# An attention block with routed experts: f16 expert inputs, fused f32 weights, and a new order of every queue

## The chip, the cores and the metric

The kernel runs on one core of one Trainium2 chip. The metric is the device time of one execution in microseconds, the median over runs. The profile shows one execution more, with its own time.

## What is computed

The reference takes x of 4 x 1024 rows of 128 and adds to it an attention and a mixture of experts, both on the normalised rows. Cut to what matters:

```python
xn = (x - mean(x)) / sqrt(var(x) + 1e-5)              # over the last axis
# attention, one head, 4 batches of 1024 rows
qkv = mix(xn, weight_qkv)   # column bands: 0..31 and 96..127 in fp16, 32..95 in fp32
q, k, v = split(qkv); q = q / sqrt(128)
y = softmax(q @ k.T) @ v
attn = y @ out_w.T + out_b
# experts: 8, each row goes to its 2 best, at most 256 rows an expert
top_vals, top_ids = top_k(xn @ router_w.T + router_b, 2)
gates = softmax(top_vals)
for e in range(8):
    tok = the rows that chose e
    a = xn[tok] @ W[e]; b = xn[tok] @ V[e]            # 128 -> 256
    ffn[tok] += ((a * b * sigmoid(b)) @ W_out[e]) * gates
out = x + attn + ffn
```

## The kernel before, in words

**Tiles and rounds.** The 4096 rows are 32 tiles of 128 rows (`NT`), eight groups of four tiles (`NG`). A group is a round g of attention: 512 queries against the 1024 keys of their batch, b = g // 2, in eight key blocks k of 128 rows (`KB`).

**Weights.** The query and key weights are fused into one matrix (`fused`, first half), and value and output weights into another (second half), so that scores are the fused query times the turned normalised rows `xT`, and the weighted values are already the output. The fusing starts from f16 pairs, a high part (HI) and the rest (LO), made on ScalarE and GpSimd (`weights_up`, `weights_low`, `weights_band`, `out_weights_up`, `out_weights_low`), turned and multiplied on TensorE.

**A round** has these steps, each a helper that is called by name from every engine's queue:

- T g: four normalised tiles are turned by TensorE; ScalarE copies the high f16 part into `xT`, VectorE the rest (`turned_high`, `turned_low`).
- Q g: the fused query in three f16 products (`queries`, `query_high`, `query_low`). V g: the values (`values`, `value_high`, `value_low`).
- `max_scores(g, t)`: TensorE writes a tile's 1024 f16 scores into psX, and VectorE takes the negative row maximum (L492). `max_columns` puts the four maxima as f16 pairs into `max_cols` (L499, L501). `masked_query` on TensorE makes, in psX, the query masked to the fp32 band and, through four more matmuls, the maxima in its first two rows, over all 128 output rows; ScalarE copies it to `qq` (L317). The product of `qq` with the low part of `xT`, whose first two rows hold constants, so takes the maximum off the scores.
- `scores(g, k)`: three f16 matmuls of 512 columns into one of three banks of psS.
- `exps(g, k)`: ScalarE writes exp as f16 into `pp` (L331), and a second time in f32, to psS (L338) or `pf` (L336). `low_of` subtracts one from the other on VectorE (L507, from psS) or GpSimd (L754, from `pf`, which has three buffers). `POOL_KB` says which blocks are GpSimd's. In `F32_ROUNDS` (0 and 1) the probabilities are kept in f32 instead (L329), with one exponential and no subtraction, and the values too (`v32`).
- `weigh_values(g, s)`: a tile's weighted values in psO, 24 f16 matmuls or 8 f32 ones. VectorE takes the reciprocal of the sum (L514) and scales the bank into `attn` (L523), which frees psO for the next tile; the last round also adds the reloaded sums there (L520).

**The experts.** R g is the router (`router`, `router_scores`). When all eight are in, VectorE picks two experts per row and builds gates, masks and counts (units C, L; `best_logits` to `row_read`). GpSimd turns the counts into lists (`slot_lists`), gathers 16 blocks of 128 rows from DRAM by indirect DMA (L777), and later adds the 16 results to `x_experts`, which starts as a copy of x (`scatter`, L788; each expert waits for the one before). On TensorE X p turns gathered rows, B e and A e multiply them with the two input weights in f32 (`branch`: two f32 matmuls of 256 columns), Y e is the output product. ScalarE applies tanh and scales Y (`tanh_of`, `y_out`, L375), VectorE does `gate_of` and `hidden_of`. When all scatters have landed, SyncE reloads the sums into `x_sb`; GpSimd adds them to `attn` for the first seven groups (`add_sums`, L795) and SyncE writes the output.

**The order.** Each engine runs one hand-written list of these calls, from first to last. Units T, R, Q, V, C, L, X, B, A, Y take the two banks of psM in turn by the list `UNITS`, and wait there for the release of the unit two places before. Semaphores count the steps between the engines. Normalised groups come from VectorE (group 0) and GpSimd (the others).

## Time and profile before

| What | us |
|---|---|
| Median of 3 runs | 191.32 (189.84 to 191.41) |
| The profiled execution | 190.94 |
| Its span, first to last instruction | 189.2 |
| TensorE matmuls busy in it | 160.3 |
| VectorE busy | 130.7 |
| GpSimd busy | 106.4 |
| ScalarE busy | 94.9 |
| Mean granted TensorE clock | 0.972 of full speed |

Times in the profile are from the start of the span. Busy time counts an instruction while it runs; instructions of one engine can overlap a little, so the distance of two starts is at times shorter than a duration. In the chain of waits a name like "PE psS L817 x3" is a stretch of three matmuls into psS that were issued through the helper in line 817. PE is TensorE, DVE VectorE, ACT ScalarE, POOL GpSimd, SP SyncE.

### The profile page before, as it was taken

What the parts mean: (1) busy time and instruction counts of PE and PEld (TensorE: products, weight loads), DVE (VectorE), ACT (ScalarE), POOL (GpSimd) and SP (SyncE); (2) the same over time, 40 slices, a digit from 0 to 9 for tenths busy, and PEclk for the clock granted to TensorE, in tenths of its full rate; (3) what the DMA queues carried; (4) which work ended last, traced back from release to release, by engine and by line L of the source; (5) the groups of instructions that cost most, each with busy time, mean ns of one, the idle gap of its engine ahead of it and who ended that gap; (6) DMA issues with size and microseconds to landing.
All of it is one profiled execution on the core that took longest, in us unless ns stands there. A gap on an engine that the chain in (4) does not pass through costs nothing.

```text
span 189.2 us, 3884 instructions
## 1 busy us (share of the span) xinstructions
PE 160.3 (85%) x1426; PEld 115.7 (61%) x1426; DVE 130.7 (69%) x341; ACT 94.9 (50%) x184; POOL 106.4 (56%) x156
## 2 busy tenths in 40 slices
PE   0063775999999999679999999589999999899984
PEld 0042333456487878347889776276689668577774
DVE  7895778669996777539586778267783797854542
ACT  3132323237747361493585473077943846769700
POOL 7799996120040077842626687827751584758940
PEclk9999998599999999999999999969999999999999
DMA  5999915910003001200303111202030311389551
GB/s 149 286 328 331 284 26 167 498 31 0 3 5 23 7 0 45 61 16 0 28 3 28 14 17 44 62 15 26 3 31 2 28 17 16 28 243 283 163 162 42
DMA packets 27234, 16.63 MB, mean 88 GB/s; under 512 B 5536, under 2 KB 26400, under 8 KB 27168
## 3 DMA queue, kind: packets, MB, share of 16 engines
q1 hardware_dynamic: 23680, 13.90, 26.3%
q0 software_dynamic: 2816, 2.16, 8.9%
q10 hardware_dynamic: 720, 0.34, 0.9%
q8 instruction: 11, 0.18, 0.3%
q14 instruction: 7, 0.06, 0.1%
HBM read 11.02 MB, written 7.60 MB: 98 GB/s over the span
## 4 chain that ended last, share of the span: by engine, by line
PE 78%; DVE 6%; issue 6%; POOL 4%; DMA 2%; ACT 1%; ACTq 1%; POOLq 0%
PE psO L817 24%; PE psS L817 23%; PE psM L817 17%; PE psX L817 11%; DMA rw_in<-in_router_wT 2%; DVE neg_max L492 2%; POOL rstd L717 2%; PE psM L851 2%; PE psM L919 1%; DVE max_cols L499 1%; DVE stats L431 1%; POOL xn L725 1%; POOL pp L677 0%; DVE xT L463 0%; DVE pp L507 0%
## 5 line engine op out<-in xcount | busy, mean ns | idle before, releaser
L331 ACT ACTIVATE pp<-psS 128x512 f16<-128x512 f32 x48 | 28.9, 602 | 26.3 <-PE psS L817 15.3
L492 DVE TENSOR_REDUCE neg_max<-psX 128x1 f32<-128x1024 f32 x30 | 36.5, 1218 | 6.5 <-PE psX L817 6.4
L817 PE MATMUL psS<-qT,xT 128*128 128x512 f16 x128 | 39.1, 388 | 0.2 <-issue 0.2
L754 POOL TENSOR_TENSOR pp<-pf,pp 128x512 f16<-128x512 f32 x18 | 23.1, 1281 | 28.6 <-ACT pf L336 28.6
L817 PE MATMUL psO<-vp,pp 128*128 128x129 f16 x528 | 34.5, 222 | 3.9 <-issue 3.0
L817 PEld LDWEIGHTS psO<-vp,pp 128*128 128x128 f16 x528 | 32.1, 98 | 8.1 <-issue 5.0
L788 POOL DMA_INDIRECT x_experts<-y_sb,to_row x16 | 25.0, 1565 | 18.7 <-ACT y_sb L375 10.5
L507 DVE TENSOR_TENSOR pp<-psS,pp 128x512 f16<-128x512 f32 x30 | 20.4, 687 | 11.7 <-ACT psS L338 11.2
L817 PE MATMUL psS<-qq,xT 128*128 128x512 f16 x64 | 24.8, 387 | 0.0
L777 POOL DMA_INDIRECT xg<-xn_gates,from_row x16 | 16.6, 1040 | 5.4 <-issue 4.4
L851 PE MATMUL psM<-ident,xn 128*128 128x128 f32 x32 | 6.9, 355 | 14.7 <-DVE xn L441 9.8
L817 PE MATMUL psX<-xT,qT 128*128 128x512 f16 x60 | 19.2, 404 | 0.1
L817 PEld LDWEIGHTS psS<-qT,xT 128*128 128x128 f16 x128 | 12.0, 100 | 11.7 <-issue 1.5
L514 DVE RECIPROCAL inv_sum<-psO 128x1 f32<-128x1 f32 x30 | 5.0, 166 | 20.5 <-PE psO L817 16.8
L338 ACT ACTIVATE psS<-psS 128x512 f32<-128x512 f32 x30 | 18.2, 606 | 0.0
L817 PE MATMUL psM<-xgT,wv 128*128 128x256 f32 x64 | 15.8, 382 | 1.1 <-issue 1.1
L817 PEld LDWEIGHTS psO<-v,pp 128*128 128x128 f32 x128 | 15.3, 191 | 0.9 <-DVE xn L523 0.2
L817 PE MATMUL psO<-v,pp 128*128 128x129 f32 x128 | 15.8, 276 | 0.0
L851 PEld LDWEIGHTS psM<-ident,xn 128*128 128x128 f32 x32 | 4.7, 180 | 17.3 <-DVE xn L441 9.8
L329 ACT ACTIVATE pp<-psS 128x512 f32<-128x512 f32 x16 | 9.4, 597 | 10.2 <-PE psS L817 9.9
L817 PEld LDWEIGHTS psM<-xgT,wv 128*128 128x128 f32 x64 | 11.8, 190 | 3.9 <-issue 1.8
L725 POOL TENSOR_SCALAR xn<-x_sb,neg_mean,rstd 128x128 f32<-128x128 f32 x28 | 12.1, 450 | 0.0
(160 smaller groups left out, 260.0 us busy)
## 6 DMA issues: line engine op xcount, KB each, us to landing
x_sb<-in_x SPq DMA_DIRECT2D x8, 256.0 KB, 5.9
xn_gates<-xn SPq DMA_DIRECT2D x4, 512.0 KB, 5.4
x_sb<-x_experts SPq DMA_DIRECT2D x8, 256.0 KB, 5.1
out<-xn SPq DMA_DIRECT2D x7, 256.0 KB, 2.5
wv<-in_w_in SPq DMA_DIRECT2D x1, 1024.0 KB, 8.3
wv<-in_v_in SPq DMA_DIRECT2D x1, 1024.0 KB, 10.3
xg<-xn_gates,from_row POOLq DMA_INDIRECT x16
x_experts<-y_sb,to_row POOLq DMA_INDIRECT x16
```

The costliest lines, as they stand in the source:

```text
L329: act.activation(pp32[:, g % 2, k, :], s, ACT.Exp, scale=1.0 / S_SCALE).then_inc(exp_f32, 1)
L331: act.activation(pp[:, g % 2, HI, k, :], s, ACT.Exp, scale=1.0 / S_SCALE)
L338: act.activation(s, s, ACT.Exp, scale=1.0 / S_SCALE).then_inc(exp_f32, 1)
L492: dve.tensor_reduce(neg_max[:, g % 2, t:t + 1], max_banks(g, t).rearrange("p a c -> p (a c)"), AX, ALU.max, negate=True).then_inc(max_s, 1)
L507: dve.tensor_tensor(pp[:, g % 2, LO, k, :], psS[:, n % 3, :], pp[:, g % 2, HI, k, :], ALU.subtract).then_inc(low_dve, 1)
L514: dve.reciprocal(inv_sum[:, t % 2:t % 2 + 1], sums[:, D:D + 1]).then_inc(inv_s, 1)
L725: ins = pool.tensor_scalar(xn[:, t, :], x_sb[:, t, :], neg_mean[:, t:t + 1], rstd[:, t:t + 1], ALU.add, ALU.mult)
L754: pool.tensor_tensor(pp[:, g % 2, LO, k, :], pf[:, u % 3, :], pp[:, g % 2, HI, k, :], ALU.subtract).then_inc(low_pool, 1)
L777: pool.indirect_dma_start(xg[:, k, :], None, xg_dram[:, :], bass.IndirectOffsetOnAxis(ap=from_row[:, k:k + 1], axis=0), bounds_check=N - 1 ...
L788: pool.indirect_dma_start(sum_dram[:, :], bass.IndirectOffsetOnAxis(ap=to_row[:, k:k + 1], axis=0), y_sb[:, k, :], None, bounds_check=N + ...
L817: return pe.matmul(o, a, b, start=first, stop=last)
L851: ins = pe.transpose(bank[:, t * P:(t + 1) * P], xn[:, g * G + t, :], ident[:])
```

## The change

- *Weights.* The f16 pairs of the attention weights go. The fp16 bands are rounded in place (ScalarE and GpSimd), three f32 turns and one f32 product per half follow, and the halves are made ready each by itself (new unit F, `fuse_queries`, `fuse_values`).
- *First two groups.* Their normalisation is halved between VectorE and ScalarE, with a square root on ScalarE and a reciprocal on VectorE in place of GpSimd's power. ScalarE loads a second table for it (`exp_table`).
- *Maxima.* `max_cols` has two columns, and TensorE writes two rows (`max_rows`). The masked query is now a ScalarE copy of the query, scaled by the band (`query_band`).
- *Probabilities.* `F32_ROUNDS` is empty: all rounds have two exponentials and a subtraction. GpSimd's blocks differ by round: 5, 6, 5, 2, 2, 2, 3 and 3 of eight.
- *Scaling.* In the first seven groups ScalarE scales the bank, after VectorE's reciprocal (`scale_out`, `inverse_sum`). The last group stays on VectorE (`finish`).
- *Experts.* Input weights become f16 pairs, times 64, in the memory of `x_sb` after its rows are normalised: ScalarE copies twice per expert (`expert_weights_high`), GpSimd subtracts (`expert_weights_low`). Gathered rows become f16 pairs (`rows_turned` on ScalarE, `rows_low` on VectorE). `branch` is six f16 matmuls of 256 columns.
- *Order.* `UNITS` and all four engine lists are new. Queries and routers come earlier, GpSimd's gathers stand in a row, all eight lists L before the first X, and the last expert output stands later among the scores.

The diff, cut:

```diff
-F32_ROUNDS = (0, 1)
-POOL_KB = (0, 3, 6)
-DVE_NORM = (0,)
-POOL_NORM = tuple(g for g in range(8) if g not in DVE_NORM)
+F32_ROUNDS = ()
+POOL_KB = ((0, 2, 3, 5, 6), (0, 1, 3, 4, 5, 7), (0, 2, 3, 5, 6), (1, 5), (1, 5), (1, 5), (0, 3, 6), (0, 3, 6))
+DVE_NORM = ((0, 0), (1, 0))
+ACT_NORM = ((0, 1), (1, 1))
+POOL_NORM = tuple((g, h) for g in range(8) for h in range(2) if (g, h) not in DVE_NORM + ACT_NORM)
...
+        w_hl = x_sb[:].rearrange("p n d -> p (n d)").bitcast(F16).rearrange("p (e s c) -> p e s c", e=E, s=2)
+        xgT = sb("xgT", [P, 2, 2, 2 * CAP], F16)
-        max_cols = sb("max_cols", [P, G, P], F16)
+        max_cols = sb("max_cols", [P, G, 2], F16)
...
         @block.scalar
-            def masked_query(g):
-                act.wait_ge(qq_ps, g + 1)
-                act.activation(qq[:, g % 2, :], psX[:, 0, :], ACT.Copy).then_inc(qq_s, 1)
+            def query_band(g):
+                act.wait_ge(q_hi, g + 1)
+                if g >= 2:
+                    act.wait_ge(s_ps, (g - 1) * KB)
+                act.activation(qq[:, g % 2, :], qT[:, HI, cols(g)], ACT.Copy, scale=mid[:, 0:1]).then_inc(qq_mid, 1)
+            def max_rows(g):
+                act.wait_ge(rows_ps, g + 1)
+                act.wait_ge(qq_mid, g + 1)
+                act.activation(qq[0:2, g % 2, :], psX[0:2, 0, :], ACT.Copy).then_inc(qq_s, 1)
+            def expert_weights_high(e):
+                act.wait_ge(w_in_s, 32)
+                for h in range(2):
+                    normalised(act, e, h)
+                act.activation(w_hl[:, e, HI, :], wv[:, e, :], ACT.Copy, scale=W_SCALE).then_inc(w_hi, 1)
+                act.activation(wv[:, e, :], wv[:, e, :], ACT.Copy, scale=W_SCALE).then_inc(w_up, 1)
+            def scale_out(g, s):
+                t = g * G + s
+                act.wait_ge(inv_s, t + 1)
+                if s == 0:
+                    act.wait_ge(xg_out[g // 2], 16)
+                act.activation(attn[:, t, :], sum_bank(t)[:, 0:D], ACT.Copy, scale=inv_sum[:, t % 2:t % 2 + 1]
+                               ).then_inc(o_act, 1)
...
+            fused_high(1); fused_high(0); exp_table(); turned_high(0)
+            normalise(1, 1); turned_high(1); query_high(0); turned_high(2); query_band(0); query_high(1)
+            query_band(1); expert_weights_high(0); expert_weights_high(1); turned_high(3)
+            expert_weights_high(2); expert_weights_high(3); expert_weights_high(4); expert_weights_high(5)
...
+            max_rows(7); scale_out(5, 3); exps(7, 0); exps(7, 1); scale_out(6, 0); exps(7, 2); exps(7, 3)
+            scale_out(6, 1); exps(7, 4); exps(7, 5); scale_out(6, 2); exps(7, 6); exps(7, 7); scale_out(6, 3)
         @block.vector
+            def rows_low(p):
+                dve.wait_ge(xgT_hi, p + 1)
+                dve.tensor_tensor(xgT[:, p % 2, LO, :], psM[:, BANK["X", p], :], xgT[:, p % 2, HI, :],
+                                  ALU.subtract).then_inc(xgT_lo, 1)
...
         @block.gpsimd
+            def expert_weights_low(e):
+                pool.wait_ge(w_hi, e + 1)
+                pool.wait_ge(w_up, e + 1)
+                pool.tensor_tensor(w_hl[:, e, LO, :], wv[:, e, :], w_hl[:, e, HI, :], ALU.subtract).then_inc(w_lo, 1)
...
+            low_of(0, 0); low_of(0, 2); low_of(0, 3); one_rows(5); low_of(0, 5); low_of(0, 6); normalise(6, 1)
+            normalise(7, 0); normalise(7, 1); expert_weights_low(3); low_of(1, 0); low_of(1, 1)
+            expert_weights_low(4); one_rows(6); low_of(1, 3); low_of(1, 4); one_rows(7); expert_weights_low(5)
+            low_of(1, 5); expert_weights_low(6); low_of(1, 7); expert_weights_low(7); gates_of_tokens()
...
+            scatter(10); scatter(11); low_of(6, 0); scatter(12); scatter(13); low_of(6, 3); low_of(6, 6)
+            scatter(14); scatter(15); low_of(7, 0); low_of(7, 3); add_sums(0); add_sums(1); low_of(7, 6)
+            add_sums(2); add_sums(3); add_sums(4); add_sums(5); add_sums(6)
         @block.tensor
             def branch(e, bank, off):
+                x_hi, x_lo = (xgT[:, e // 2 % 2, h, e % 2 * CAP:(e % 2 + 1) * CAP] for h in (HI, LO))
                 for c in range(HB):
-                    ins = mm(bank[:, c * CAP:(c + 1) * CAP], wv[:, e, off + c * P:off + (c + 1) * P],
-                             xgT[:, e // 2 % 2, e % 2, :], True, True)
+                    o = bank[:, c * CAP:(c + 1) * CAP]
+                    wh, wl = (w_hl[:, e, h, off + c * P:off + (c + 1) * P] for h in (HI, LO))
+                    mm(o, wh, x_hi, True, False)
+                    mm(o, wh, x_lo, False, False)
+                    ins = mm(o, wl, x_hi, False, True)
-            def masked_query(g):
+            def max_rows(g):
                 pe.wait_ge(max_lo, g + 1)
-                pe.wait_ge(consts, 2)
-                mm(psX[:, 0, :], ident_mid[:], qT[:, HI, cols(g)], True, False)
                 for t in range(G):
-                    ins = mm(psX[:, 0, t * P:(t + 1) * P], max_cols[:, t, :], ident16[:], False, t == G - 1)
-                ins.then_inc(qq_ps, 1)
+                    ins = mm(psX[0:2, 0, t * P:(t + 1) * P], max_cols[:, t, :], ident16[:], True, True)
+                ins.then_inc(rows_ps, 1)
...
+                mm(psO[:, 0:D], wT[:, 0:D], wT[:, D:2 * D], True, True).then_inc(fused_ps[0], 1)
+            turn_weights(); fuse_queries(); unit("F", 0); unit("T", 0); unit("T", 1); unit("R", 0)
+            unit("R", 1); queries(0); unit("T", 2); queries(1); max_scores(0, 0); max_scores(0, 1)
+            unit("T", 3); unit("R", 2); max_scores(0, 2); max_scores(0, 3); unit("R", 3); max_rows(0)
+            unit("T", 4); scores(0, 0); max_scores(1, 0); unit("T", 5); scores(0, 1); scores(0, 2)
...
+            max_scores(2, 1); unit("T", 6); scores(1, 2); scores(1, 3); max_scores(2, 2); unit("T", 7)
+            unit("R", 6); scores(1, 4); max_scores(2, 3); weigh_values(0, 0); unit("R", 7); scores(1, 5)
...
+            scores(6, 0); scores(6, 1); unit("Y", 7); max_scores(7, 2); weigh_values(5, 0); scores(6, 2)
+            scores(6, 3); scores(6, 4); max_scores(7, 3); weigh_values(5, 1); scores(6, 5); scores(6, 6)
+            weigh_values(5, 2); scores(6, 7); max_rows(7); weigh_values(5, 3); scores(7, 0); scores(7, 1)
+            weigh_values(6, 0); scores(7, 2); scores(7, 3); weigh_values(6, 1); scores(7, 4); scores(7, 5)
+            weigh_values(6, 2); scores(7, 6); scores(7, 7); weigh_values(6, 3); weigh_values(7, 0)
+            weigh_values(7, 1); weigh_values(7, 2); weigh_values(7, 3)
```

## Rows read from the trace of the kernel before

**Rows 1.** The page, busy us, share of the span and instructions

```profile
PE 160.3 (85%) x1426; PEld 115.7 (61%) x1426; DVE 130.7 (69%) x341; ACT 94.9 (50%) x184; POOL 106.4 (56%) x156
```

**Rows 2.** The chain of waits, startup: start us, us, what

```profile
20.12 1.46 PE psS L817 x3
...
35.01 1.28 PE psS L817 x3
```

**Rows 3.** The chain of waits, dense part and end

```profile
52.36 1.78 PE psO L817 x16
...
61.27 0.44 PE psX L817 x5
...
120.91 2.57 issue
...
139.97 1.73 PE psM L817 x8
...
151.46 0.43 PE psX L817 x2
...
154.94 0.89 PE psM L817 x8
...
167.22 1.29 PE psS L817 x6
...
168.52 1.37 PE psO L817 x24
...
180.99 1.53 PE psO L817 x24
```

**Rows 4.** The table of stretches: width, busy (instructions) by engine, clock, DMA share, GB/s

```profile
40.00:50.00 10.00, 9.88 (x88) 5.53 (x88) 8.95 (x21) 6.57 (x13) 0.97 (x4) 1.00 0.06 14
...
120.00:130.00 10.00, 7.43 (x51) 5.42 (x49) 4.35 (x11) 5.54 (x11) 5.67 (x6) 0.83 0.13 30
```

**Rows 5.** The timeline of ScalarE near the end: start us, us, instruction

```profile
170.95 0.60 ACT L331 ACTIVATE pp<-psS 128x512 f16<-128x512 f32 x1
171.43 0.62 ACT L338 ACTIVATE psS<-psS 128x512 f32<-128x512 f32 x1
```

**Rows 6.** Groups by line and shape: busy us, mean ns, idle before

```profile
L788 POOL DMA_INDIRECT x_experts<-y_sb,to_row x16 | 25.0, 1565 | 18.7 <-ACT y_sb L375 10.5 <-DMA x_experts<-y_sb,to_row 5.3 <-issue 2.8
...
L754 POOL TENSOR_TENSOR pp<-pf,pp 128x512 f16<-128x512 f32 x18 | 23.1, 1281 | 28.6 <-ACT pf L336 28.6
...
L523 DVE TENSOR_SCALAR xn<-psO,inv_sum 128x128 f32<-128x128 f32 x28 | 9.8, 351 | 1.5
...
L375 ACT ACTIVATE y_sb<-psM,xg 128x128 f32<-128x128 f32 x16 | 5.0, 363 | 4.2 <-PE psM L817 4.2
...
L298 ACT ACT_TABLE_LOAD x1 | 1.3, 1283 | 3.2 <-issue 3.2
...
L380 ACT ACTIVATE pp<-pp 128x384 f16<-128x384 f32 x1 | 0.5, 522 | 0.0
```

**Rows 7.** The timeline of VectorE: start us, us, instruction

```profile
5.11 0.87 DVE L431 BATCH_NORM_STATS2 stats<-x_sb 128x6 f32<-128x128 f32 x4 [0.23 <-DMA x_sb<-in_x]
...
24.61 1.23 DVE L492 TENSOR_REDUCE neg_max<-psX 128x1 f32<-128x1024 f32 x1 [0.81 <-PE psX L817]
...
25.75 1.22 DVE L492 TENSOR_REDUCE neg_max<-psS 128x1 f32<-128x1024 f32 x1
...
159.60 1.91 DVE L499 TENSOR_SCALAR max_cols<-neg_max 128x4 f16<-128x4 f32 x1
...
162.76 0.68 DVE L475 SCALAR_TENSOR_TENSOR vp<-psM,vp 128x512 f16<-128x512 f32 x1
...
163.35 0.68 DVE L507 TENSOR_TENSOR pp<-psS,pp 128x512 f16<-128x512 f32 x1
```

**Rows 8.** The reload of the sums into x_sb: duration ns, first and last start, landing

```profile
L278 SPq DMA_DIRECT2D x_sb<-x_experts x8: 365/598/1405, 164.9 to 169.9; - x8
...
DMA to landing us min/median/max: 2.6/5.1/5.4
```

More of the change, by code:

```diff
@@ L59, in pool_lows, with f32_before @@
     return sum(1 for k in range(n) if pool_has(k))
+def f32_before(g):
+    return sum(1 for r in F32_ROUNDS if r < g)
 def block_kernel(nc, x, w_qkv, out_wT, out_b, router_wT, router_b, w_in, v_in, w_out, out):
@@ L121, in block_kernel @@
         owT_in = early[:, 3 * D:4 * D]
-        w_hl, wT = (early[:, c * D:(c + 3) * D].bitcast(F16).rearrange("p (s c) -> p s c", s=2) for c in (4, 7))
-        qkv_up, owT_up = early[:, 10 * D:13 * D], early[:, 13 * D:14 * D]
+        wT = early[:, 4 * D:7 * D]
+        w_f16 = early[:, 7 * D:10 * D].bitcast(F16)[:, 0:3 * D]
         wv = sb("wv", [P, E, 2 * H])
@@ L243, in query_bank, with fused_bank, normalised, half @@
             return (psS[:, 2, :], psO[:])[g] if g < 2 else psM[:, BANK["Q", g], :]
+        def fused_bank(c):
+            return psO[:] if c == 0 else psM[:, BANK["F", 0], :]
         def sum_bank(t):
             return psX[:, 1, :] if t in (NT - 3, NT - 1) else psO[:]
+        def normalised(engine, g, h):
+            if (g, h) in DVE_NORM:
+                engine.wait_ge(xn_dve, DVE_NORM.index((g, h)) + 1)
+            elif (g, h) in ACT_NORM:
+                engine.wait_ge(xn_act, ACT_NORM.index((g, h)) + 1)
+            else:
+                engine.wait_ge(xn_pool, POOL_NORM.index((g, h)) + 1)
+        def half(g, h):
+            return range(g * G + 2 * h, g * G + 2 * h + 2)
+        def summed(engine, t):
+            if t < FUSED_G * G:
+                engine.wait_ge(o_act, t + 1)
+            else:
+                engine.wait_ge(o_dve, t + 1 - FUSED_G * G)
         def max_banks(g, t):
@@ L844, in turn @@
             def turn(g, bank):
-                if g in DVE_NORM:
-                    pe.wait_ge(xn_dve, DVE_NORM.index(g) + 1)
-                else:
-                    pe.wait_ge(xn_pool, POOL_NORM.index(g) + 1)
                 pe.wait_ge(consts_i, 6)
-                for t in range(G):
-                    ins = pe.transpose(bank[:, t * P:(t + 1) * P], xn[:, g * G + t, :], ident[:])
+                for h in range(2):
+                    normalised(pe, g, h)
+                    for t in half(g, h):
+                        ins = pe.transpose(bank[:, (t - g * G) * P:(t - g * G + 1) * P], xn[:, t, :], ident[:])
                 ins.then_inc(t_ps, 1)
             def router(g, bank):
-                pe.wait_ge(small_lo, 3)
+                pe.wait_ge(rw_lo, 1)
                 pe.wait_ge(xT_lo, g + 1)
@@ L954, in unit @@
                     values(i, bank)
+                elif kind == "F":
+                    fuse_values(bank)
                 elif kind == "C":
@@ new lines, in _ @@
+            weigh_values(0, 2); queries(7); scores(2, 0); max_scores(3, 0); weigh_values(0, 3); scores(2, 1)
+            scores(2, 2); scores(2, 3); unit("C", 0); weigh_values(1, 0); unit("C", 1); unit("V", 3)
+            max_scores(3, 1); unit("V", 4); scores(2, 4); scores(2, 5); scores(2, 6); max_scores(3, 2)
+            weigh_values(1, 1); unit("L", 0); unit("L", 1); max_scores(3, 3); weigh_values(1, 2); scores(2, 7)
+            unit("L", 2); max_rows(3); weigh_values(1, 3); unit("L", 3); max_scores(4, 0); unit("L", 4)
```

450 lines of the change are left out of this document (218 added, 232 removed), and 14 rows, old and new, of the table UNITS.

## The prediction

> **What bounds the kernel now.** I read the page's busy line first, then the chain of waits in order of time, then the table of stretches, then single prices. The busy line has TensorE at 160.3 of 189.2 us, VectorE at 130.7, GpSimd at 106.4, ScalarE at 94.9 [rows 1]. The chain shows three parts. In the startup TensorE waits for others: the first query matmul starts only at 20.12, after the fused weights, and round 0's first scores at about 35 [rows 2]. From the first weighing of values at 52.36 on, the chain is nearly all TensorE, unit after unit back to back [rows 3]. The end follows the last weighing by some 2.5 us (reciprocal, scaling, output DMA). So a change counts in two ways: how early the dense part starts, and how much TensorE work is in it.
>
> Prices of TensorE units come from the chain [rows 3]: two f16 score blocks 1.29 (0.645 each), an f16 weighing tile 1.37, an f32 one 1.78, a pair of row-maximum matmuls 0.43, a masked query with its maxima 0.44, two f32 expert branches 1.73, an expert output 0.89. From 52.36 to the end of the span are 136.8 us. By the order in the code, what runs in them is 51 score blocks (32.9), 22 maximum pairs (9.5), 8 f32 and 24 f16 tiles (14.2 + 32.9), 6 masked queries (2.6), 16 branches (13.8), 8 outputs (7.1), and queries, values, counts, lists and turned rows (some 10.7, mostly four queries and six value units at a score block's price): 123.7. The other 13.1 us are loss: single gaps, of which the longest is 2.57 at 120.91 [rows 3], a stretch around it at a granted clock of 0.83 [rows 4], and the tail.
>
> **The change, part by part.** *No round multiplies f32 probabilities:* 8 tiles go from 1.78 to 1.37, 3.3 us off TensorE. *f16 expert inputs:* a branch becomes 6 f16 matmuls of 256 columns, 1536 columns, as many as a score block's three of 512; so 0.65 in place of 0.865, 16 times: 3.4 us. Bounds: 0.54 if the two chunks overlap, 0.86 if the six weight loads hold them up; I take 0.65, by the score block, the nearest row. *Two-row maxima:* the 512-column masked query goes, four 128-column matmuls stay, half of 0.44: six times 0.22 in the dense part, 1.3 us. The rest of the dense part's decrease is work moved ahead of it: two maximum pairs, a query and a value unit (router unit 7 moves the other way).
>
> The new dense part is 51 score blocks (32.9), 20 pairs (8.6), 32 tiles (43.8), 6 row units (1.3), 16 branches (10.4), 8 outputs (7.1) and 9.7 of the rest: 113.8 us.
>
> *What pays for it.* Rounds 0 and 1 now need a second exponential each (16 more) and a subtraction: 5 on VectorE, 11 on GpSimd. Two exponentials start 0.48 apart on ScalarE [rows 5], so 16 cost 7.8. GpSimd's subtraction is 1.28 by the mean of its line [rows 6]; its total goes from 18 to 28, and 8 subtractions for the expert weights are of the same shape: 18 x 1.28 = 23 us more. The weight preparation that goes and four fewer normalised tiles give back some 7, so GpSimd rises from 106 to about 122. VectorE gives up 28 scalings of 0.35 (9.8 us) [rows 6] and takes on 6 subtractions, two value and four row residuals at 0.59 each, the distance of two starts [rows 7]: 7.1. ScalarE gets the 28 scalings at the price of y_sb's, 0.36 (10 us), 16 weight copies (128x384 is 0.52, so by size between 0.5 and 0.75 for 128x512; I take 0.6: 9.6), 8 banded query copies (4.8), and a second table load of 1.28 [rows 6]. It ends near 127. None passes TensorE's total, so where they matter is local.
>
> *Startup.* The fused weights needed a chain of GpSimd steps; now one f32 product per half, after three f32 turns. VectorE begins its statistics at 5.11 [rows 7] in both. Its new queue up to the low half of the fused query weights is five statistics groups (0.87 each), three moment groups, two halves of a normalisation, two turned residuals and small pieces: some 10 us with the waits for ScalarE, so the first query runs at 16 to 17 in place of 20.1. The four maxima of round 0 then have one turned residual among them in place of two: first maximum near 21 (24.61 now [rows 7]), the fourth done near 27, row maxima 28. ScalarE is near it: after the second query it has six expert-weight pairs (7.2) and a turn before the row maxima, done at 29 to 30. So the first scores come at 29.5 in place of 34.8 to 35.0. Bounds 27.5 (VectorE alone) and 32 (ScalarE at 0.75 a copy).
>
> From there to the first weighing TensorE has 18.8 us: 13 score blocks, 8 pairs, T5 to T7, R4 to R6, three queries, three values, one row unit. VectorE has more: 8 maxima, 1.14 apart [rows 7] (9.1), 15 half-rate pieces at 0.59 (8.9), the last statistics and router rows (3.5), 21.5 in all, starting at about 28.5. GpSimd has the last normalisations, five subtractions of round 0 and three of expert weights, done at 43 by its prices, so it is covered; if it slips by over 7 us it takes over. First weighing at 50.5; bounds 48.3 (TensorE alone) and 54.5 (VectorE with 0.2 us of wait per piece).
>
> *Moved steps.* Scaling on ScalarE makes the hand-over of the single sum bank longer: matmul, reciprocal on VectorE, then a scaling queued behind exponentials on ScalarE, then the next tile on TensorE. In the last rounds two score blocks (1.29) cover it; behind one exponential pair the hand-over is 0.2 + 0.97 + 0.36, about 1.5, so 0.2 may show there. I cost it at nothing, with up to 0.5 per tile as the upper end, the slower rival below. Per 2.66 us of such a cycle ScalarE has four exponentials and a scaling, 2.3: it holds. The wait in front of a scaling also holds ScalarE's exponentials queued behind it, and through them the score banks.
>
> *Tail.* On GpSimd the last two scatters now stand behind the subtraction of round 6, block 6. Now the reload of the sums is first issued at 164.9, 10.0 us after the last expert output at 154.94, and lands by about 175.3 [rows 3, 8]; its last piece is needed when the last round's first tile ends, at 182.5 [rows 3]. In the new order block (6,6) comes 6.9 us of TensorE after that output, its exponentials and subtraction 2.3 more, two scatters of 1.57 follow [rows 6], and with an estimated 2 us for the gaps and their landing the reload starts some 14.5 after the output. From that output the end is also 3 us nearer, so the slack of 7 us is gone: 0 to 2.5 us lost; I take 1.3. SP's output stores queue behind that reload.
>
> *The shared port.* Column maxima are copied by a VectorE tensor_scalar that takes 0.17 as a rule, yet 1.91 at 159.60 [rows 7] while GpSimd was scattering and subtracting. So a meeting costs VectorE up to 1.7 us. Before, the routing chain on VectorE ran with GpSimd nearly idle (0.97 us busy from 40 to 50 [rows 4]); now expert-weight subtractions run beside it. One meeting more, half of it reaching TensorE: 0.9. None more is 0, five at half are 4.3.
>
> The Trainium skill ("SBUF — State Buffer", section "Who interferes with whom") says that VectorE and GpSimd share one pair of ports under an exclusive lock, and that VectorE is blocked for a whole GpSimd instruction where its own has two SBUF inputs or runs in a two-port mode. The row of 1.91 agrees with a block of that kind, though one row is no rule. By the rule alone all routing steps with two SBUF inputs would be exposed; that is the port rival.
>
> **The sum.** 50.5 + 113.8 + 13.1 (the loss, taken over as it is) + 1.3 + 0.9 = 179.6 us of span. The profiled execution took 190.94 with a span of 189.2, so 1.7 lie around it: 181.3, and I say 181. That execution is 0.4 under the median shown, which I leave in the range.
>
> **Rivals.** (1) *It flows better:* the loss is gaps of one particular order; if the 2.57 at 120.91, the slow clock after it and half of the rest don't recur, the time is 175. For: no engine comes near TensorE's total. Against: ScalarE and GpSimd are fuller than before.
> (2) *The port:* ten routing and slot steps on VectorE meet GpSimd's subtractions and wait about half of 1.28 each, 6 us, with TensorE behind it: 187. For: the 1.91, and a VectorE that is busy 8.95 of 10 us there already [rows 4]. Against: GpSimd was also at work during other column maxima, which passed.
> (3) *Branches not cheaper, or startup only half as good:* 16 x 0.2 or some 3 us later: 184 to 185.
> (4) *Slower, the hand-over of the sum bank:* 28 times the scaling on ScalarE comes late, behind two exponential pairs or waiting for its reciprocal behind a maximum (1.14). At 0.5 us shown per tile it is 14 us: 195. It decides the sign from 0.36 per tile on, 10 us in all. Against: in most of the order one to three units lie between tiles; today TensorE waits for VectorE's scaling almost nowhere.
> (5) *It doesn't do what it says:* stalls in the new queues eat the work taken off TensorE; the time is 190 to 192.
>
> **How the numbers follow.** The forecast has 0.60, (1) 0.13, (2) 0.09, (3) 0.08, (4) 0.05, (5) 0.05. A range of 175 to 188 takes in (1) from its time up, the bounds of the startup, the tail and the port, and leaves out (4), (5) and the far side of (1), under 2 in 10. About 1% is what a measurement of this kernel can tell from no change. Faster by over 1% is everything but (4), (5) and a little of the far end of (2): 0.89; within 1% 0.05; slower 0.06.
>
> **What would show it.** Right: first scores on TensorE near 29.5, first weighing near 50.5, a pair of branches near 1.3, every tile near 1.37, and TensorE idle about 10 us after 50. Wrong: idle time on TensorE released by xn on ScalarE over 10 us in all (rival 4), VectorE's routing steps far longer than in the trace of before (rival 2), a GpSimd subtraction or a turned tile ending the wait for the first weighing (GpSimd's share too large there), or the last round waiting for the reloaded sums by over 2.5 us.

## The result, and the profile after

The changed kernel takes 188.14 us (median of 10 runs, 186.43 to 189.5) against 190.69 for the kernel before on the same chip (189.46 to 191.97): a ratio of 0.9864, interval 0.982 to 0.9908. It is faster by 1.4%, where some 5% was forecast; 188.14 lies just outside the forecast range. The profiled execution took 188.51 us with a span of 186.7. A profile shows one execution, and those of experiments 3, 6, 9 and 11 were some 2 us slower than the medians given.

The page's busy line, and two groups of VectorE by line (busy us, mean ns of one), first in the changed kernel and then in the kernel before:

```profile
PE 155.0 (83%) x1509; PEld 109.6 (59%) x1509; DVE 134.5 (72%) x330; ACT 125.8 (67%) x260; POOL 120.1 (64%) x159
...
L599 DVE SCALAR_TENSOR_TENSOR max_cols<-neg_max,max_cols 128x4 f16<-128x4 f32 x8 | 5.4, 679 | 0.3
L597 DVE TENSOR_SCALAR max_cols<-neg_max 128x4 f16<-128x4 f32 x8 | 4.5, 562 | 0.1
...
L499 DVE TENSOR_SCALAR max_cols<-neg_max 128x4 f16<-128x4 f32 x8 | 3.1, 388 | 0.1
...
L501 DVE SCALAR_TENSOR_TENSOR max_cols<-neg_max,max_cols 128x4 f16<-128x4 f32 x8 | 1.4, 178 | 0.3
```

TensorE has 5.3 us less to do than in [rows 1]; ScalarE at 125.8 and GpSimd at 120.1 are where the forecast put them (127, 122). The two groups copy four column maxima per round, the same work in both kernels, and are new in size: means of 562 and 679 ns for 388 and 178.

The timeline of TensorE (start us, us, instruction, idle before it and what ended it), to set against [rows 2, 3]:

```profile
14.43 1.01 PE L902 MATMUL psS<-xT,fused 128*128 128x512 f16 x2
...
28.92 1.06 PE L902 MATMUL psS<-qT,xT 128*128 128x512 f16 x2
...
51.26 1.53 PE L902 MATMUL psO<-vp,pp 128*128 128x129 f16 x24
...
57.06 0.39 PE L902 MATMUL psX<-ident,max_cols 128*2 128x128 f16 x4 [0.65 <-DVE max_cols L599]
60.33 1.54 PE L902 MATMUL psO<-vp,pp 128*128 128x129 f16 x24 [1.49 <-ACT xn L442]
62.76 0.60 PE L902 MATMUL psM<-xT,fused 128*128 128x512 f16 x2 [0.89 <-DVE qT L567]
...
78.34 1.54 PE L902 MATMUL psO<-vp,pp 128*128 128x129 f16 x24 [1.01 <-ACT xn L442]
...
100.14 1.53 PE L902 MATMUL psO<-vp,pp 128*128 128x129 f16 x24
...
106.90 1.80 PE L902 MATMUL psO<-vp,pp 128*128 128x129 f16 x24 [3.49 <-issue]
...
177.36 1.53 PE L902 MATMUL psO<-vp,pp 128*128 128x129 f16 x24 [1.17 <-DVE pp L605]
```

The startup came as forecast: the first query matmul at 14.43 (16 to 17 forecast, 20.12 before), the first scores at 28.92 (29.5), the first weighing at 51.26 (50.5). What was to follow in 129 us takes 135.4. The gaps show where: three at 57 to 63, one at 78 (with smaller ones at 68.6, 81.7 and 94.6), a long one at 106.9. Two rows of stretches (width, TensorE busy, granted clock, DMA share, GB/s) show what the long one brings with it:

```profile
100.00:110.00 10.00, 6.08 (x69) 0.90 0.18 42
110.00:120.00 10.00, 9.93 (x78) 0.76 0.23 30
```

TensorE is idle for 3.9 of 10 us, and then its clock falls to the lower level for part of the next 10. [Rows 4] has the same pair of marks in the kernel before, at 120 to 130.

The timelines of VectorE and GpSimd in the changed kernel show two different things behind these gaps:

```profile
24.02 0.92 DVE L597 TENSOR_SCALAR max_cols<-neg_max 128x4 f16<-128x4 f32 x1
24.98 2.46 DVE L599 SCALAR_TENSOR_TENSOR max_cols<-neg_max,max_cols 128x4 f16<-128x4 f32 x1
...
53.80 0.99 DVE L636 TENSOR_TENSOR ta<-logits,top 128x256 f32<-128x256 f32 x1
54.82 1.08 DVE L597 TENSOR_SCALAR max_cols<-neg_max 128x4 f16<-128x4 f32 x1
55.93 1.07 DVE L599 SCALAR_TENSOR_TENSOR max_cols<-neg_max,max_cols 128x4 f16<-128x4 f32 x1
56.92 1.45 DVE L639 TENSOR_TENSOR ta<-ta,rank 128x256 f32<-128x256 f32 x1
...
101.70 0.69 DVE L702 SCALAR_TENSOR_TENSOR hidT<-psM,silu 128x512 f32<-128x512 f32 x1
106.28 0.17 DVE L611 RECIPROCAL inv_sum<-psO 128x1 f32<-128x1 f32 x1 [3.88 <-remote]
...
25.16 2.26 POOL L853 TENSOR_TENSOR x_sb<-wv,x_sb 128x512 f16<-128x512 f32 x2
...
54.72 1.15 POOL L853 TENSOR_TENSOR x_sb<-wv,x_sb 128x512 f16<-128x512 f32 x1
55.84 1.14 POOL L832 TENSOR_TENSOR pp<-pf,pp 128x512 f16<-128x512 f32 x1
56.95 1.15 POOL L853 TENSOR_TENSOR x_sb<-wv,x_sb 128x512 f16<-128x512 f32 x1
...
104.36 1.01 POOL L860 DMA_INDIRECT xg<-xn_gates,from_row  x1 [0.30 <-issue]
105.67 1.01 POOL L860 DMA_INDIRECT xg<-xn_gates,from_row  x1 [0.30 <-issue]
```

First, a VectorE step on four columns, 0.17 us by itself, lasts from 24.98 to 27.44 while GpSimd has two subtractions from 25.16 to 27.42; at 54.8 to 58.4 there are three steps in a row of which two end with a GpSimd subtraction (55.90 and 57.00, against 55.87 and 56.98) and the third 0.27 us behind one. Second, at 102 VectorE has its next step's input (the tile on TensorE that began at 100.14 ended at 101.67) and yet starts it at 106.28, in a streak of seven gathers that GpSimd issues 1.32 us apart from 97.67 to 106.7.

So three theories went into the experiments. T1: VectorE is blocked by GpSimd's subtractions, and TensorE behind it. T2: the streak of gathers stalls TensorE. T3: scaling the sum bank on ScalarE hands it over late.

### The profile page after: what moved, and what is told of

It reads as the page before. It is cut to its first block, busy times and chain, and to the rows that moved or that the text cites. A ratio compares the mean times of both kernels' runs of the same rounds, so it can differ in the third digit from the quotient of the medians.

```text
span 186.7 us, 4157 instructions
## 1 busy us (share of the span) xinstructions
PE 155.0 (83%) x1509; PEld 109.6 (59%) x1509; DVE 134.5 (72%) x330; ACT 125.8 (67%) x260; POOL 120.1 (64%) x159
## 4 chain that ended last, share of the span: by engine, by line
PE 58%; DVE 25%; ACT 7%; issue 3%; another core or an unknown queue 3%; DMA 2%; DVEq 0%; ACTq 0%
PE psO L902 18%; PE psS L902 16%; PE psM L902 12%; PE psX L902 8%; DVE neg_max L590 6%; DVE max_cols L599 2%; PE psM L936 2%; DMA x_sb<-in_x 2%; DVE stats L504 2%; DVE pp L605 2%; DVE max_cols L597 2%; PE psM L1011 1%; ACT own L390 1%; ACT pp L367 1%
## 5 line engine op out<-in xcount | busy, mean ns | idle before, releaser
L902 PE MATMUL psO<-vp,pp 128*128 128x129 f16 x720 | 46.3, 220 | 8.5 <-ACT xn L442 3.9
L902 PEld LDWEIGHTS psO<-vp,pp 128*128 128x128 f16 x720 | 43.0, 97 | 14.9 <-issue 6.3
L832 POOL TENSOR_TENSOR pp<-pf,pp 128x512 f16<-128x512 f32 x28 | 32.7, 1177 | 21.7 <-ACT pf L372 21.4
L367 ACT ACTIVATE pp<-psS 128x512 f16<-128x512 f32 x64 | 38.7, 605 | 10.4 <-PE psS L902 7.9
L442 ACT ACTIVATE xn<-psO,inv_sum 128x128 f32<-128x128 f32 x28 | 10.3, 369 | 14.1 <-DVE inv_sum L611 13.7
L372 ACT ACTIVATE pf<-psS 128x512 f32<-128x512 f32 x28 | 17.2, 615 | 0.0
L902 PE MATMUL psM<-xgT,x_sb 128*128 128x256 f16 x96 | 12.6, 273 | 0.1
L902 PEld LDWEIGHTS psM<-xgT,x_sb 128*128 128x128 f16 x96 | 9.0, 98 | 3.3 <-DVE xgT L687 0.6
L902 PE MATMUL psM<-wo,hidT 128*128 128x128 f32 x64 | 10.6, 317 | 0.5 <-DVE silu L694 0.4
L902 PEld LDWEIGHTS psM<-wo,hidT 128*128 128x128 f32 x64 | 9.7, 225 | 2.0 <-DVE silu L694 0.7
```

The source lines that it names most:

```text
L367: act.activation(pp[:, g % 2, HI, k, :], s, ACT.Exp, scale=1.0 / S_SCALE)
L372: act.activation(pf[:, u % 3, :], s, ACT.Exp, scale=1.0 / S_SCALE).then_inc(exp_f32, 1)
L442: act.activation(attn[:, t, :], sum_bank(t)[:, 0:D], ACT.Copy, scale=inv_sum[:, t % 2:t % 2 + 1]).then_inc(o_act, 1)
L832: pool.tensor_tensor(pp[:, g % 2, LO, k, :], pf[:, u % 3, :], pp[:, g % 2, HI, k, :], ALU.subtract).then_inc(low_pool, 1)
L902: return pe.matmul(o, a, b, start=first, stop=last)
```

## The experiments

Each ratio below is to the kernel before, measured beside it on the same chip. The changed kernel was not run beside them; it stands at its 0.9864 (0.982 to 0.9908), and runs on different chips are compared by these ratios.

**1. GpSimd only writes.** In rounds 0 to 2, and in the same way for all expert weights:

```
+                if g < 3:
...
+                    pool.memset(v32[:, 0:7, :], 0.0).then_inc(one_cols, 1)
...
+                    pool.memset(pp[:, g % 2, LO, k, :].bitcast(I32), 0).then_inc(low_pool, 1)
+                    return
                 pool.tensor_tensor(pp[:, g % 2, LO, k, :], pf[:, u % 3, :], pp[:, g % 2, HI, k, :],
```

> Left out: the low halves of the probabilities of rounds 0 to 2 and of all expert weights. GpSimd's 18 plus 8 subtractions with two SBUF inputs become a memset of as much time (903 columns) and a short memset, so that GpSimd is about as busy and its instructions come in the same order, but it reads nothing. Theory T1 (VectorE is blocked by GpSimd's subtractions, 24 to 62 us, and TensorE waits behind it for some 3 us): the column maxima come back from a mean of 0.56 to about 0.17, the first routing steps from 0.8-1.5 to about 0.4, and the time falls by 3 to 4 us against the changed kernel, to a ratio of 0.967 to 0.972. Theory T2 (the loss is the stall in the streak of gathers at 101 to 107 and the slow clock after it): the small VectorE steps may become short, but the time stays within 1 us (0.982 to 0.99). Theory T3 (scaling of the sum bank on ScalarE): the same as T2. If the port holds for writes too, the small steps stay long and nothing changes.

180.53 us, ratio 0.94 (0.9327 to 0.9473). VectorE's steps as above, and the fills that run beside them:

```profile
50.97 0.42 DVE L636 TENSOR_TENSOR ta<-logits,top 128x256 f32<-128x256 f32 x1
51.42 0.20 DVE L597 TENSOR_SCALAR max_cols<-neg_max 128x4 f16<-128x4 f32 x1
51.66 0.17 DVE L599 SCALAR_TENSOR_TENSOR max_cols<-neg_max,max_cols 128x4 f16<-128x4 f32 x1
...
50.49 0.86 POOL L836 MEMSET v<- 128x903 f32 x1 [1.40 <-ACT pf L372]
51.29 0.31 POOL L838 MEMSET pp<- 128x256 int32 x1
```

The routing step runs in 0.42 us beside a fill. The gaps at 57 to 63 are gone, the first weighing starts at 48.43, and the span is 179.7, 7.0 less: T1 holds, with more than the 3 to 4 us that I gave it. Of the 7.0, 2.8 lie ahead of the first weighing and 3.3 are gaps outside the stall (7.3 to 4.0). Another 2.4 are less work, and not all of that need be the port: in this run the granted clock was already 0.50 at 100 to 102, where TensorE was busy for 0.36 of 2 us, so part of the lower clock fell into the stall. The stall itself is still there and 1.5 us longer (5.02 us of TensorE).

**2. Short fills.** The same without the long fill.

> Left out: as before it, the low halves of the probabilities of rounds 0 to 2 and of all expert weights; here GpSimd's 26 subtractions become short memsets alone, so GpSimd has some 25 us less to do. T1 by the port: the same 3 to 4 us as with the writes alone (0.965 to 0.972). If GpSimd's own load is what delays (a first weighing that waits for low halves), this one gains more than the other by over 1 us. T2, T3: 0.98 to 0.988, by what fewer waits for low halves give.

181.53 us, 0.9479 (0.9406 to 0.9552). GpSimd has 20.8 us less to do (99.3 against 120.1; it is 24 subtractions, 16 in rounds 0 to 2 and 8 for the weights, not 26) and the time is that of experiment 1: what costs is the meeting, not GpSimd's load.

**3. At most two gathers under way.**

```
+                if k >= 2:
+                    pool.wait_ge(gathered[k - 2], 16)
                 pool.indirect_dma_start(xg[:, k, :], ...).then_inc(gathered[k], 16)
```

> Nothing is left out. Each gather waits on GpSimd until the gather two before it has landed, so no more than two are under way; a gather then takes longer on GpSimd, by its landing. T2 (the stall of all engines at 101.5 to 107 comes of many gathers queued one behind another): the stall of 3.5 us on TensorE goes, and with it the stretch at half clock after it (3.3 us): 4 to 7 us faster than the changed kernel, ratio 0.95 to 0.966, and the granted clock from 108 to 115 is full. T1 and T3: no change, 0.982 to 0.99, or a little slower as GpSimd waits. If the stall is something else that falls into this time (it stays at 101 to 107 whatever the gathers do), the stall remains and the time is as T1 says.

181.93 us, 0.9462 (0.9396 to 0.9527). The stall and its "remote" wait are gone; the seven gathers follow each other after 1.58 to 1.89 us. A new gap of 2.27 us at 110.9 waits for the third group's rows.

**4. Scaling back on VectorE.**

```
                 dve.reciprocal(inv_sum[:, t % 2:t % 2 + 1], sum_bank(t)[:, D:D + 1]).then_inc(inv_s, 1)
+                if g < FUSED_G:
...
+                    dve.tensor_scalar(attn[:, t, :], sum_bank(t)[:, 0:D], inv_sum[:, t % 2:t % 2 + 1], None,
```

ScalarE's `scale_out` does nothing in this run.

> Nothing is left out. The scaling of the sum bank of groups 0 to 6 goes back from ScalarE to VectorE, right behind the reciprocal; all else as in the changed kernel. T3 (the hand-over queued on ScalarE behind exponentials costs some 2 us): TensorE's waits for the scaled tile (3.9 us before weighing tiles) go, 2 to 4 us faster, ratio 0.966 to 0.977. The rival: VectorE, 134.5 us busy, gets 28 x 0.35 = 10 us more in stretches where row maxima already end TensorE's waits, and the time stays or rises by up to 2 us, 0.985 to 0.998. T1, T2: within 1 us of the changed kernel.

188.09 us, 0.981 (0.9744 to 0.9875): nothing. The waits for the scaled tile at 78 and 82 are replaced by waits for VectorE's row maxima (1.27 us at 74.9) and for their copy (1.02 at 81.0). T3 falls as a reason by itself.

**5 and 6. Pace, or number under way?** A half-microsecond fill ahead of each gather and no wait; and a wait for the gather four before.

```
+                if k >= 1:
...
+                    pool.memset(v32[:, 0:3, :], 0.0).then_inc(one_cols, 1)
```

```
+                if k >= 4:
+                    pool.wait_ge(gathered[k - 4], 16)
```

> Nothing is left out. Ahead of each gather but the first GpSimd fills 387 columns of a scratch tile, about 0.5 us, and waits for no landing; a streak of seven gathers then takes about as long as with at most two under way (1.8 us from one to the next, 1.32 in the changed kernel). If it is the pace of the gathers that holds TensorE's completions, the stall at 101 to 107 and the half clock after it go as they did there: ratio 0.94 to 0.955. If it is the number under way, that is a wait for the landing, that matters, the stall stays and the time is that of the changed kernel, 0.98 to 0.99.

> Nothing is left out. Each gather waits until the gather four before it has landed. A gather lands well within four of GpSimd's gather times, so by the pace theory this changes nothing: the stall stays, ratio 0.98 to 0.99. By the theory of many gathers under way the stall goes and TensorE's wait of 2.3 us for the fourth group's rows, which the limit of two brought, goes as well: 0.93 to 0.942.

Paced: 182.46 us, 0.9574 (0.9505 to 0.9643). Four under way: 187.71, 0.9781 (0.971 to 0.9852), with gathers 1.32 us apart as without a limit. The timeline and the stretches of the paced run:

```profile
99.94 1.02 POOL L863 DMA_INDIRECT xg<-xn_gates,from_row  x1 [0.16 <-issue]
101.56 1.02 POOL L863 DMA_INDIRECT xg<-xn_gates,from_row  x1 [0.17 <-issue]
...
110.68 0.63 PE L1014 MATMUL psM<-ident,xg 128*128 128x128 f32 x4 [2.27 <-DMA xg<-xn_gates,from_row]
...
100.00:110.00 10.00, 8.40 (x101) 1.00 0.20 51
110.00:120.00 10.00, 9.32 (x79) 1.00 0.22 35
```

and GpSimd and VectorE with four under way:

```profile
102.94 1.01 POOL L862 DMA_INDIRECT xg<-xn_gates,from_row  x1 [0.30 <-DMA xg<-xn_gates,from_row]
...
107.63 0.17 DVE L611 RECIPROCAL inv_sum<-psO 128x1 f32<-128x1 f32 x1 [5.28 <-remote]
```

With 1.62 us from gather to gather there is no stall and the clock stays full; with 1.32 it is there, whether a limit of four stands or not. So slowing the gathers is enough, without any wait for a landing. That the number under way plays no part is not shown: the limit of four held nothing up (the 0.30 us ahead of a gather is what stands there without it), a gather landed 2.5 to 3.8 us after its issue, and where the stall went (experiments 3 and 5) pace and number fell together.

**7. The kernel before, with two under way.** The edit of experiment 3 alone.

> The kernel before with at most two gathers under way, nothing else changed. Its trace has the same kind of stall in both of its streaks of eight gathers (TensorE idle for 1.4 us at 77 and 2.6 us at 121, half clock from 124 to 127). If the stall is a matter of the gathers alone, the kernel before gains 3 to 6 us by the same limit, ratio 0.97 to 0.985, and about half or more of what the changed kernel gained by it was there to be had before the change. If it belongs to the changed kernel's order, this one gains nothing or loses 1 to 2 us by later rows, 0.995 to 1.01.

182.45 us, 0.9566 (0.9507 to 0.9625), more than expected. Its stretches where [rows 4] had 7.43 busy and 0.83:

```profile
110.00:120.00 10.00, 10.00 (x105) 1.00 0.17 43
120.00:130.00 10.00, 10.00 (x55) 1.00 0.21 28
```

The stall was there before the change and cost no less: 8.4 us of span. With the gathers slowed in both kernels, hardly anything is left of the change's worth: 182.46 in experiment 5 against 182.45, measured side by side. The two are slowed by different edits, and both changed ones have the 2.27 us wait for rows; by the same edit it is 0.9462 (experiment 3, another chip) against 0.9566, intervals that overlap.

**8. Expert-weight subtractions moved.** Nothing left out, GpSimd's order alone:

```
-one_rows(2); expert_weights_low(0); one_rows(3); expert_weights_low(1); expert_weights_low(2); spread_of(4)
+one_rows(2); one_rows(3); spread_of(4); expert_weights_low(0); expert_weights_low(1)
...
-low_of(1, 0); low_of(1, 1); expert_weights_low(4); ...; low_of(1, 7); expert_weights_low(7); gates_of_tokens()
+low_of(1, 0); low_of(1, 1); ...; low_of(1, 7); gates_of_tokens()
...
+low_of(2, 3); expert_weights_low(2); ...; expert_weights_low(5); low_of(2, 5)
+low_of(2, 6); expert_weights_low(6); expert_weights_low(7); slot_lists(0)
```

> Nothing is left out. GpSimd's subtractions for the expert weights are moved out of the stretches in which VectorE has its column maxima and the first routing steps: two behind the statistics of the fifth piece, four behind the subtraction of round 2, block 3, two ahead of the slot lists. T1: the step of 2.46 us at 25 becomes 0.17, the first routing steps and column maxima at 54 to 61 shrink by half or more (the subtractions of round 1 stay there); first scores 1.5 to 2 us earlier, 3 to 5 us faster than the changed kernel, ratio 0.96 to 0.972. If it were GpSimd's load and not the meeting, the weights come later and nothing is gained: 0.98 to 0.99. The stall at the gathers stays in both.

185.85 us, 0.9742 (0.9683 to 0.9801), less than expected. The first weighing is 2.4 us earlier, at 48.90. Then the moved ones meet other steps:

```profile
65.62 2.37 DVE L670 TENSOR_SCALAR before_end<-slot_row,end 128x256 f16<-128x256 f16 x2
68.03 2.57 DVE L673 SCALAR_TENSOR_TENSOR in_tile<-slot_row,start,before_end 128x256 f16<-128x256 f16 x2
...
66.74 4.86 POOL L853 TENSOR_TENSOR x_sb<-wv,x_sb 128x512 f16<-128x512 f32 x4
...
71.78 1.03 PE L904 MATMUL psX<-xT,qT 128*128 128x512 f16 x2 [2.92 <-DVE neg_max L590]
```

Beside GpSimd's row of subtractions four VectorE steps take 4.94 us, and TensorE waits 2.92 us behind the row maximum queued after them. The order made this meeting, and it can take it away:

**9. Moved, held and paced.** Experiments 8 and 5 together, and

```
+                if e == 2:
+                    pool.wait_ge(in_tile_s, NB)
```

> Nothing is left out. The moved expert-weight subtractions of the earlier run, with the four behind round 2 now held until VectorE's slot steps are done (in the earlier run they met those: 2.37 and 2.57 us in place of 1.46 and 0.88, and TensorE idle for 2.9 us at 69 to 72), together with the half-microsecond fill ahead of each gather. If port and gather pace are two separate losses, their gains add: 6.2 us of span by the pace, 3.4 by the moved weights, 2 to 2.5 by the avoided meeting, 174.5 to 175.5 of span, ratio 0.92 to 0.932. If one only hides the other, or the waits move to the next unit, it stays at 0.945 or above.

178.33 us, 0.9239 (0.9178 to 0.9301), as expected by the ratio; the spans of its executions but the profiled one are 175.5 to 176.7, up to 1.2 above the sum. Its rows:

```profile
66.76 1.46 DVE L670 TENSOR_SCALAR before_end<-slot_row,end 128x256 f16<-128x256 f16 x2
68.25 0.88 DVE L673 SCALAR_TENSOR_TENSOR in_tile<-slot_row,start,before_end 128x256 f16<-128x256 f16 x2
...
69.30 4.49 POOL L855 TENSOR_TENSOR x_sb<-wv,x_sb 128x512 f16<-128x512 f32 x4 [1.37 <-DVE in_tile L673]
```

The same instructions in the other order: 2.34 us in place of 4.94, and TensorE's gap is 0.31.

**10. Scatters ahead.** Experiment 9, and on GpSimd `scatter(14); scatter(15)` ahead of `low_of(6, 6)`.

> As the run beside it, and the last two scatters go ahead of the subtraction of round 6, block 6, as the kernel before had them. The prediction's tail term: the reload of the sums then starts some 3 us earlier and the last round no longer waits for it; TensorE's gap of 1.17 us ahead of the last weighing tiles goes and the time falls by 1 to 1.5 us (ratio lower by 0.005 to 0.008). Rival: that gap comes of VectorE's last subtraction and of scaling, not of the reload; then nothing changes, within 0.3 us of span.

180.85 us, 0.934 (0.9265 to 0.9416): no gain, and 2.5 us slower than experiment 9 beside it. The traces do not show why: the two profiled executions differ by 0.6 us of span (179.4 and 178.8), and that lies ahead of the first weighing (50.69 and 50.03), long before the steps that were moved. The reload of the sums now starts 10.5 us ahead of the last tiles' start (159.60 against 170.11; in the changed kernel 7.6, 169.79 against 177.36), and the gap stays:

```profile
170.11 1.53 PE L909 MATMUL psO<-vp,pp 128*128 128x129 f16 x24 [1.17 <-DVE pp L605]
```

It waits for VectorE's last subtraction, not for the sums.

**11. Half the pause.** A fill of 129 columns; gathers 1.40 us apart.

> The changed kernel with a shorter fill ahead of each gather (129 columns, about 0.2 us in place of 0.5), so that a gather follows the other after about 1.4 us, between 1.32 (stall) and 1.62 (none). If the pace has a limit between, the stall is there in full or not at all; if the loss grows with the pace, it is 1 to 3 us in place of 3.5, the time between 0.957 and 0.98 of before. If it is gone, TensorE's wait for the third group's rows, 2.27 us at the slower pace, shrinks by about 1 us: ratio 0.95 to 0.955.

184.97 us, 0.9566 (0.9493 to 0.9639). TensorE has gaps of 0.75, 1.57 and 1.79 at 94 to 108 in the profiled execution; by the ratio the run is as fast as experiment 5 (0.9574, another chip). So there is no sharp limit that I could place: somewhere between 1.32 and 1.62 us the loss shrinks.

**12. Writes only, and paced.** Experiments 1 and 5 together.

> Left out: the low halves of the probabilities of rounds 0 to 2 and of all expert weights; GpSimd's subtractions there are fills that only write, as in the first run, and each gather has the half-microsecond fill ahead of it. If the port's cost is separate from the stall, the span is 179.7 less 6, 173 to 174.5, ratio 0.91 to 0.92. If the port's gain in the first run was partly a chance of the stall's timing, it is 176 or more, 0.93.

180.86 us, 0.9379 (0.9309 to 0.945), a miss: as slow as experiment 1. The stall is gone, but:

```profile
50.39 0.42 DVE L636 TENSOR_TENSOR ta<-logits,top 128x256 f32<-128x256 f32 x1
50.85 5.54 DVE L597 TENSOR_SCALAR max_cols<-neg_max 128x4 f16<-128x4 f32 x1
...
51.08 0.84 POOL L862 MEMSET v<- 128x903 f32 x1
...
56.06 0.30 POOL L864 MEMSET x_sb<- 128x256 int32 x1
```

A step of 0.17 us waits 5.54 us until GpSimd's row of fills ends at 56.36; TensorE is idle for 3.65 us behind it. In experiment 1 the same step took 0.20 at 51.42, inside such a row (50.49 to 57.10): it ended at 51.62, as one fill gave way to the next. So fills can block this one-input step, though not the two-input steps beside it, and whether it slips in between two of them is a matter of a few tenths.

**13. Scaling first on ScalarE.**

```
-own_slots(); exps(2, 4); exps(2, 5); scale_out(1, 1); exps(2, 6); query_band(4); scale_out(1, 2)
+own_slots(); scale_out(1, 1); exps(2, 4); exps(2, 5); exps(2, 6); scale_out(1, 2); query_band(4)
...
-value_high(7); scale_out(2, 1)
+scale_out(2, 1); value_high(7)
```

> Nothing is left out. On ScalarE alone three steps change places: the scaling of the second tile of round 1 goes ahead of two exponential blocks, that of its third tile ahead of a banded query copy, that of the second tile of round 2 ahead of a value copy. If T3 as the order on ScalarE holds, TensorE's waits for the scaled tile at 78, 82 and 95 (1.01, 0.50 and 0.48 us in the changed kernel) fall to 0.3 each at most, and the time by 1 to 1.5 us: ratio 0.978 to 0.982. If the scaling itself is late (its reciprocal on VectorE, or the slot copies ahead of it), the waits stay within 0.2 of their size and the time is that of the changed kernel, 0.982 to 0.99.

187.41 us, 0.9779 (0.9727 to 0.983). Two of the three waits go (1.01 and 0.50), the third shrinks to 0.24, and a new one takes their place:

```profile
81.69 0.38 PE L902 MATMUL psX<-ident,max_cols 128*2 128x128 f16 x4 [1.70 <-DVE max_cols L599]
...
80.56 1.07 DVE L599 SCALAR_TENSOR_TENSOR max_cols<-neg_max,max_cols 128x4 f16<-128x4 f32 x1
...
79.34 2.27 POOL L832 TENSOR_TENSOR pp<-pf,pp 128x512 f16<-128x512 f32 x2 [7.18 <-ACT pf L372]
```

The order on ScalarE was late, as T3 says, but the next unit is held by another meeting with GpSimd (1.07 in place of 0.17), so little comes of it.

**14. All together.** Experiments 9 and 13, with the third group's turn behind a score block.

> Nothing is left out. The moved and held expert-weight subtractions, the paced gathers and the three exchanged steps on ScalarE together; and the turn of the third group's gathered rows goes behind round 4's first score block on TensorE, with its copies on ScalarE and VectorE (TensorE waited 2.3 us for those rows with paced gathers). By the sum of its parts 1 to 1.5 us by the scaling and 0.7 by the later turn under the moved, held and paced kernel: span 175 to 177 where that had 178.8, ratio 0.908 to 0.92. If the waits only move on, it stays at 0.92 to 0.93.

178.66 us, 0.9354 (0.9314 to 0.9395), outside both ratios given. The span is 176.5 as expected, but so are most spans of experiment 9, and the time is the same (178.33). By the ratio it is behind experiment 9 (0.9239), because the kernel before ran faster on this chip (191.1 against 192.81). What was exchanged on ScalarE and TensorE added nothing that can be measured.

## Why the prediction was wrong

The span, split for six kernels. Work and idle time are sums over TensorE's timeline from the first weighing to its last matmul; the last column is what follows that. Gaps under 0.15 us count as work.

| kernel | first weighing | work | idle | after it | span |
|---|---|---|---|---|---|
| before | 52.2 | 127.0 | 7.5 | 2.5 | 189.2 |
| before, two gathers (7) | 51.8 | 124.7 | 1.8 | 2.5 | 180.8 |
| changed | 51.3 | 120.9 | 10.8 | 3.7 | 186.7 |
| changed, paced (5) | 50.7 | 117.4 | 8.7 | 3.7 | 180.5 |
| changed, writes only (1) | 48.4 | 118.5 | 9.0 | 3.7 | 179.7 |
| all together (14) | 49.3 | 117.0 | 6.6 | 3.7 | 176.5 |

- **The step that failed is the loss, "13.1 taken over as it is", with 0.9 for the port and 1.3 for the tail.** Of the 10.8 us idle in the changed kernel the stall is 3.5, the three gaps at 57 to 63 are 3.0 and go with GpSimd's reads (experiment 1), and 2.4 are waits for the scaled tile at 68.6 to 94.6, a term that the forecast put at nothing. The kernel before had 1.8 outside its stalls (experiment 7). Nor were the 13.1 all gaps: of the 13.3 that the table gives for it (137.0 from the first weighing to the end, less the 123.7 counted) 7.5 are idle time, 2.5 the end, 2.3 work at the lower clock and 1.0 work that the count missed. So I should not have carried over a sum whose idle part was mostly one thing, the stall, and otherwise small, into an order with VectorE and GpSimd side by side at 50 to 62.
- **The port** was rival 2, and its mechanism is right: the routing steps and the column maxima meet the subtractions that the change brought. In time I had 0.9 in the forecast and 6 in the rival; writing alone gains 7.0 of span (its parts are with experiment 1), so 0.9 was far too little. By the Trainium skill ("SBUF — State Buffer", section "Who interferes with whom") a GpSimd instruction that only writes leaves VectorE's instructions with two SBUF inputs alone, while tensor_scalar can be in a two-port mode, which any GpSimd instruction blocks. Experiments 1 and 12 agree: 0.42 for a two-input step beside a fill, 5.54 for the tensor_scalar; that this step was in a two-port mode is not shown.
- **The stall** was in both, so that taking it over cost the forecast little: 8.4 us of span before, 6.2 after with a new wait of 2.3 in it. It hid that the kernel before had its cheapest 8 us outside the change. With it the lower clock also recurs: 120.9 of work against 117.4 without.
- **TensorE's work** was mis-sized by 3.6: 117.4 at full clock against 113.8. By kind, in experiment 5: weighing tiles 45.6 (43.8 forecast), scores 33.5 (32.9), row maxima 2.0 (1.3), outputs 7.4 (7.1); branches at 10.5, maximum pairs at 8.8 and the rest at 9.7 are as forecast. The count for the kernel before was low by 1.0 (124.7 against 123.7), so 2.6 of it counts.
- **Startup** was right as a sum, and partly by chance: it came in at 51.3 with meetings of 2.8 us in it, so without them it would have been 2 us better than forecast.
- **The tail** was right in size (3.7 against 2.5 behind the last matmul, 1.2 for 1.3) and wrong in its reason: a reload 2.9 us earlier left the 3.7 as they were (3.6 in experiment 10). The trace of the changed kernel has another order there: GpSimd adds the sums of five groups behind its last subtraction, until 182.66 (two groups in the kernel before), the store of the seventh group follows at 182.7 and the last four stores behind it, up to 184.6, a microsecond after VectorE was done (183.60). That this is the cause was not tried.
- **Rival 4**, the hand-over at 0.5 per tile, shows at 2.4 us in all (3.9 with the 1.49 at 60.33, where the reciprocal had to wait behind VectorE's routing steps), and could not be had back by either of two ways (experiments 4 and 13), since VectorE is the next to be late.

Together: 0.8 at the first weighing, 2.6 by the work, 1.2 by more work at the lower clock (3.5 us against 2.3), 5.6 by idle time outside the stall (10.8 less 3.5, against 1.8), less 2.2 by a shorter stall (3.5, against 7.5 less 1.8), less 0.1 at the tail and 0.9 that the forecast gave to the port: 7.0, and the span missed by 7.1 (186.7 against 179.6).

## What to carry to other kernels

Before a loss is carried from one profile into a forecast, take it apart: one gap that several engines share, with the clock down after it, is a thing of its own, and slowing the gathers by 0.3 us each was worth more here than the whole change. Work given to GpSimd is not free because GpSimd is idle: its subtractions were paid by VectorE's small steps beside them, so place them beside VectorE's reductions from PSUM (1.21 us beside GpSimd's subtractions as without them), and hold them there with a semaphore where an order alone lets them slide. After each repair look for what is late next: twice here removed waits came back at the next units, at about the same size (experiments 4 and 13).

## What the runs showed of the hardware

- Gathers issued by GpSimd 1.32 us apart stalled the other engines after some four to six of them, in both kernels. Results of TensorE reached VectorE late: a tile whose record ends at 101.67 was taken at 106.28, and in the kernel before one that ends at 118.54 at 122.87. ScalarE was held as well: in experiment 4 the two went on within 0.12 us of each other (107.62, 107.74). At 1.62 us (experiment 5), and with at most two under way (1.58 to 1.89 us apart in experiment 3; in experiment 7 by turns 1.31 to 1.47 and 1.87 to 2.02), there is no trace of it; a limit of four that left the gathers at 1.32 does not help. What in the chip holds them stays open; no run here tells a late matmul from a late signal.
- VectorE can wait not for one GpSimd instruction but for an unbroken row of them: 2.46 us behind two subtractions, 5.54 us behind eleven fills. It need not: at 54.8 to 57.0, in a row of five subtractions, two steps each got through after one of them, and in experiment 8 four steps, in a row of seven, took 1.19 to 1.37 us each. The page of the Trainium skill named above speaks of one whole instruction, which fits the second kind; when it becomes a row, no run here shows.
